# Attention 1's stream times the row sums in PSUM, eight raw FFN chunks, early dummies and reordered stages

## Chip, cores and metric

The kernel runs on all eight cores of one Trainium2 chip, each core with one batch element (128 tokens of width 128) of the same program. The metric is device time in microseconds of one execution, which is the time of the slowest core.

## What is computed

Two transformer layers on x (8, 128, 128), with a context of 120 rows per batch element:

```
x = x + cross_attention_16_heads(keys = values = ctx, queries = layernorm(x))      # attention 0, heads of 8
x = x + moe(layernorm(x))            # 2 shared and 16 routed experts of width 64, top 4, gelu
x = x + cross_attention_1_head(layernorm(x), ctx, mask)                            # attention 1
y = layernorm(x)
q, k, v = fff_q(y), fff_k(y), fff_v(y)   # tree of depth 4 picks 1 of 16 leaves, each a relu MLP of width 64
x = x + softmax(q @ k.T / sqrt(128)) @ v
```

The layer norms have no weights: (x - mean) / sqrt(var + 1e-5). The three feed-forward nets are computed for all leaves at once (24 chunks of 128 hidden rows, 8 for each net), and the leaves not taken are masked to zero.

## The kernel before

Each core works in one pass without loops over data. Every engine has its own list of instructions, written out by hand in the order in which it runs them, and semaphores tie the lists together. Nothing reorders them: an instruction that waits holds all behind it on its engine. A float32 matmul of the program is two instructions on TensorE, a transpose is one.

**Front (L382 to L398, L524 to L534).** Five dummy matmuls of zeros, 512 columns wide (`warm`, L514), run before the input lands. Then FOLD multiplies the query and key weights of attention 0, x0b (x less its mean) is transposed, rstd of layer norm 0, which POOL makes (L247) from ve0 (VectorE, L388), is spread over the partitions by a transpose (L531), and the query matmul follows (L534). VectorE scales the result to qT0 (L398).

**Attention 0 (L536 to L615).** Scores in four row tiles (L539), transposed scores (L544), VectorE's row maxima (`negative_max`), which `less_max(p)` subtracts in PSUM (L551), ScalarE's Exp (L306), then `denominators(p)` and `values(p)` (L558). WOC_P and CVO_P are small weight products. ScalarE copies woc (L309). POOL centres the down weights of the mixture of experts (`downc`, L262) from VectorE's `dsum` (L403).

**Router and experts (L616 to L663).** The stream x1c (128 columns and its mean in column 129) is transposed and copied to xcT[1] by ScalarE, behind aK (L316, L318). Products of the context for attention 1 lie between (aK, cB, VO). The logits go from xcT[1] to the router, VectorE scales xnT[1], and the up chunks follow. ScalarE loads the Gelu table, runs five Gelus, loads the Exp table.

**Attention 1 (L666 to L679, L335 to L341, L455 to L468).** After the exp, TensorE transposes p1 (L675), ScalarE copies p1T, TensorE multiplies p1T with the values, centred, with their mean as column 129 (`vom`), into MIX1. VectorE forms the stream x3c = MIX1 / row sum + x2c (L468), and TensorE transposes it (L684), ScalarE copies xcT[3] (L341). Meanwhile VectorE forms the mean square of x3c (L366) and POOL rstd(3) (L219). Dummies fill TensorE's waits.

**FFN (L687 to L764).** The first four up chunks are made from xcT[3], which is not normalized yet (`ffn_up_raw`, group 0), and VectorE multiplies them with rstd(3) afterwards (`scaled`, L479). All others use xnT[3] (`ffn_up`, L714). The node scores (L700) give `right` (L474), the tree's counts (L723) give `taken` (L482), the mask of leaves. Bias and relu of groups 1, 2 and 4 are ScalarE's (L347) with POOL multiplying by the mask (L289); groups 0, 3 and 5 are VectorE's (L487, L491). `ffn_down(g)` (L731) waits for each group. The self-attention at the end is woven between the last down products: SS (L756), P2T (L760), MIX2 (L764).

SyncE issues the loads at the start; the change touches no DMA.

Of the kernel before, what the change touches and what calls it, by code (L numbers as in the profile page):

```python
# [16 lines left out]
ALU = mybir.AluOpType  # L17
# [4 lines left out]
B, T, D = 8, 128, 128  # L22
# [12 lines left out]
BY_ACT = (1, 2, 4)  # L35
# [20 lines left out]
def build(nc: bass.Bass, x, ctxT, packv, packc, tree, up0, down0, w1, w2, leafb, out):  # L56
    stack = ExitStack()
    with stack:
# [64 lines left out]
        p1T = sb("p1T", [S2, T])  # L123

# [5 lines left out]
        scaled, biased = sb("scaled", [128, 4, T]), sb("biased", [128, NETS * CH, T])  # L130
# [34 lines left out]
        s_dmean, s_lsum, s_asum = sem("down_mean"), sem("exp_sum"), sem("attn1_sum")  # L165
# [19 lines left out]
        OT, DEN, CTXW, Y0, CTXP, VO = bank[5], bank[6], bank[4], bank[1], bank[7], bank[3]  # L185
        XT1, LOG, RB1, UP, GATE, Y1 = bank[1], bank[2], bank[6], (bank[5], bank[4], bank[1], bank[2], bank[3]), bank[6], bank[0]
        XT2, S1, P1T_P, MIX1 = bank[1], bank[2], bank[3], bank[4]
        XT3, RB3, NODE = bank[5], bank[6], bank[7]
# [26 lines left out]
        def _(pool):  # L215
# [34 lines left out]
            for p in range(PER):  # L250
# [11 lines left out]
            pool.tensor_tensor(downc[:, :, 0:D], down0_sb[:, :, :], downc[:, :, D:DM].broadcast_to([128, CHUNKS0, D]), ALU.subtract  # L262
                               ).then_inc(s_downc, 1)
# [6 lines left out]
            pool.wait_ge(s_cpr, 3)  # L270
            pool.wait_ge(s_mk, 2)
            pool.tensor_tensor(aKm[:, :], aK[:, :], mscale[:, :], ALU.mult).then_inc(s_mk, 1)
            pool.wait_ge(s_cpr, 5)
            pool.tensor_tensor(cmask0[:, :], cB[:, :], mscale[:, :], ALU.mult).then_inc(s_mk, 1)
            pool.tensor_scalar(vom[:, D:DM], vosum[:, :], 1.0 / D, None, ALU.mult).then_inc(s_vom, 1)
            pool.wait_ge(s_mk, 4)
            pool.tensor_tensor(cmask[:, :], cmask0[:, :], mneg[:, :], ALU.add).then_inc(s_mk, 1)
            pool.wait_ge(s_vom, 1)
# [5 lines left out]
            pool.tensor_scalar(x3full[:, :], xc[3][:, 0:D], xc[3][:, D:DM], None, ALU.add).then_inc(s_x3f, 1)  # L284
# [7 lines left out]
        def _(act):  # L292
# [27 lines left out]
            act.wait_ge(s_cp, 5)  # L320
# [538 lines left out]
```

## Time and profile before

| | |
|---|---|
| median of 3 timed runs | 46.17 us (46.16 to 46.3) |
| the profiled execution's own time | 45.68 us |
| its span on the slowest core (core 3) | 43.9 us |
| spans of the cores | 41.6 to 43.9 us |
| busy on core 3: TensorE, VectorE, ScalarE, POOL | 38.2, 22.7, 18.3, 16.3 us |
| dummies (L517), 19 of 512 columns | 6.3 us |

The profile shows one execution on the slowest core; the other cores can be asked for separately. The difference of the second and third line is what lies around the first and the last instruction. Busy time of TensorE counts dummies too, so the 38.2 us are not all work. In rows in order of time, the first column is the start in us from the start of the span, the second the time until the last of the group ends, the bracket at the end the idle time of that engine before the group and who ended it. `x2` counts instructions.

### The profile page before, as it was taken

The numbers are of one execution on the slowest core, as the hardware profiler recorded it, in microseconds if no ns is written. First come the engines' busy times: TensorE is split into PE (matmuls) and PEld (weight loads), VectorE is DVE, ScalarE is ACT, GpSimd is POOL, SyncE is SP. The second block draws the span as 40 slices with busy tenths as digits, with TensorE's granted clock in tenths as the row PEclk, the third lists the DMA queues.
The fourth block names the chain that finished last, engine by engine and source line by source line (L and its number), as shares of the span: only waits on it lengthen the run. The fifth ranks groups of instructions, "written<-read, shape, count | busy, mean of one in ns | idle before, by whom it ended". The sixth has DMA issues, their size and how long they took to land.

```text
span 43.9 us, 888 instructions; the slowest of 8 cores (41.6 to 43.9 us)
## 1 busy us (share of the span) xinstructions
PE 38.2 (87%) x323; PEld 29.0 (66%) x323; DVE 22.7 (52%) x60; ACT 18.3 (42%) x52; POOL 16.3 (37%) x43
## 2 busy tenths in 40 slices
PE   1998969999999997699999799999999999999400
PEld 1216643779778793699954152877999999995200
DVE  0025220599706453948971585256999993231310
ACT  0859600004890555899972321103892702006000
POOL 4997056000199018892005001900199580000000
PEclk9999999999999999999999999999999999999999
DMA  0123996999999999999810000000000000000001
GB/s 0 47 82 34 209 240 181 234 278 311 274 305 314 280 314 295 336 314 336 336 56 0 0 0 0 15 7 0 0 0 0 0 0 0 0 0 0 0 4 56
DMA packets 1503, 5.33 MB, mean 121 GB/s; under 512 B 175, under 2 KB 860, under 8 KB 1244
## 3 DMA queue, kind: packets, MB, share of 16 engines
q1 hardware_dynamic: 1356, 5.21, 40.7%
q10 hardware_dynamic: 144, 0.08, 0.6%
q8 instruction: 2, 0.03, 0.3%
q14 instruction: 1, 0.01, 0.1%
HBM read 5.22 MB, written 0.07 MB: 121 GB/s over the span
## 4 chain that ended last, share of the span: by engine, by line
PE 79%; DVE 6%; DMA 5%; issue 3%; ACT 2%; DVEq 0%
PE bank L729 13%; PE bank L714 11%; PE bank L640 5%; DMA xw<-in_x 5%; PE bank L558 5%; PE bank L655 5%; PE bank L539 5%; PE bank L517 4%; PE bank L544 4%; PE bank L551 3%; PE bank L690 2%; PE bank L534 2%; PE bank L525 2%; PE bank L595 1%; PE bank L764 1%
## 5 line engine op out<-in xcount | busy, mean ns | idle before, releaser
L517 PE MATMUL bank<-zero 128*128 128x512 f16 x19 | 6.3, 446 | 1.0 <-DVE zero L382 1.0
L289 POOL TENSOR_TENSOR hid<-biased,taken 128x512 f32<-128x512 f32 x3 | 3.9, 1284 | 3.8 <-ACT biased L347 3.7
L714 PE MATMUL bank<-x3nT,w_sb 128*128 128x128 f32 x40 | 5.2, 281 | 0.0
L347 ACT ACTIVATE biased<-bank,pc 128x128 f32<-128x128 f32 x12 | 3.4, 370 | 3.9 <-PE bank L714 3.9
L219 POOL TENSOR_TENSOR rstd<-ve,minushalf 128x1 f32<-128x1 f32 x3 | 1.7, 569 | 8.6 <-DVE ve L366 8.6
L714 PEld LDWEIGHTS bank<-x3nT,w_sb 128*128 128x128 f32 x40 | 4.7, 192 | 0.3 <-issue 0.2
L306 ACT ACTIVATE probT<-bank 120x512 f32<-120x512 f32 x4 | 2.3, 597 | 5.4 <-PE bank L551 5.3
L729 PE MATMUL bank<-hid,w_sb 128*128 128x128 f32 x32 | 3.7, 275 | 0.0
L729 PEld LDWEIGHTS bank<-hid,w_sb 128*128 128x128 f32 x32 | 3.7, 192 | 0.0
L491 DVE SCALAR_TENSOR_TENSOR hid<-biased,taken 128x512 f32<-128x512 f32 x3 | 3.5, 1166 | 0.1
L517 PEld LDWEIGHTS bank<-zero 128*128 128x128 f16 x19 | 2.1, 117 | 2.1 <-DVE zero L382 1.0
L378 DVE TENSOR_REDUCE negmax<-bank 128x4 bf16<-128x480 f32 x4 | 2.4, 650 | 2.1 <-PE bank L539 2.1
L640 PE MATMUL bank<-x1nT,up_sb 128*128 128x128 f32 x18 | 2.4, 279 | 0.7 <-DVE x1nT L374 0.7
L640 PEld LDWEIGHTS bank<-x1nT,up_sb 128*128 128x128 f32 x18 | 2.2, 194 | 0.9 <-issue 0.9
L544 PEld LDWEIGHTS bank<-qT,keys_by 32*120 32x120 f32 x32 | 2.0, 318 | 0.9 <-issue 0.9
L539 PE MATMUL bank<-keys_by,qT 32*128 32x480 f32 x8 | 2.0, 1083 | 0.4 <-DVE qT L398 0.4
L729 PE MATMUL bank<-w_sb,hid 128*128 128x128 f32 x16 | 2.3, 275 | 0.0
L262 POOL TENSOR_TENSOR downc<-down_sb,downc 128x1152 f32<-128x1152 f32 x1 | 2.1, 2130 | 0.1
L729 PEld LDWEIGHTS bank<-w_sb,hid 128*128 128x128 f32 x16 | 2.0, 191 | 0.0
L655 PE MATMUL bank<-downc,gated 128*128 128x129 f32 x16 | 2.0, 276 | 0.0
L260 POOL TENSOR_SCALAR downc<-dsum 128x9 f32<-128x9 f32 x1 | 0.3, 273 | 4.5 <-DVE dsum L403 4.5
L544 PE MATMUL bank<-qT,keys_by 32*120 32x128 f32 x32 | 1.9, 416 | 0.0
(177 smaller groups left out, 74.6 us busy)
## 6 DMA issues: line engine op xcount, KB each, us to landing
w_sb<-in_w SPq DMA_DIRECT2D x2, 1536.0 KB, 15.0
down_sb<-in_down SPq DMA_DIRECT2D x1, 576.0 KB, 6.0
up_sb<-in_up SPq DMA_DIRECT2D x1, 576.0 KB, 8.8
pc<-in_packc SPq DMA_DIRECT2D x1, 318.0 KB, 7.1
pv<-in_packv SPq DMA_DIRECT2D x1, 192.0 KB, 2.9
leafb_sb<-in_leafb SPq DMA_DIRECT2D x1, 192.0 KB, 9.3
xw<-in_x ACTq DMA_DIRECT2D x1, 74.0 KB, 2.2
ctxT_sb<-in_ctxT SPq DMA_DIRECT2D x1, 64.0 KB, 2.0
```

Source lines behind the costliest of these rows:

```text
L289: pool.tensor_tensor(hid[:, 4 * g:4 * g + 4, :], biased[:, 4 * g:4 * g + 4, :], taken_of(g), ALU.mult).then_inc(s_hp, 1)
L306: act.activation(probT[:, p, :], SCT[p][0:S2, :], ACT.Exp, scale=SCALE).then_inc(s_p, 1)
L347: last = act.activation(biased[:, k, :], FUP[g % 4][:, k % 4 * T:(k % 4 + 1) * T], ACT.Relu, bias=pc[:, C_B1 + k:C_B1 + k + 1])
L378: dve.tensor_reduce(negmax[:, p, :], SC[p][:, 0:GROUPS * S2].rearrange("t (j k) -> t j k", k=S2), AX.X, ALU.max, negate=True).then_inc(s_n ...
L491: dve.scalar_tensor_tensor(hid[:, 4 * g:4 * g + 4, :], biased[:, 4 * g:4 * g + 4, :], 0.0, taken_of(g), ALU.max, ALU.mult).then_inc(s_hv, 1)
L517: pe.matmul(where[:, :], zero[:, :].broadcast_to([128, 128]), zero[:, :].broadcast_to([128, 512]), start=True, stop=True)
L539: pe.matmul(SC[p][:, 0:GROUPS * S2], qT0[32 * p:32 * p + 32, :], keys_by[32 * p:32 * p + 32, :, :].rearrange("d j k -> d (j k)"), start=Tr ...
L544: pe.matmul(SCT[p][0:S2, j * T:(j + 1) * T], keys_by[32 * p:32 * p + 32, j, :], qT0[32 * p:32 * p + 32, :], start=(j == 0), stop=False, ti ...
L640: last = pe.matmul(UP[i][:, (c - c0) * T:(c - c0 + 1) * T], up0_sb[:, c * 128:(c + 1) * 128], src[:, :], start=True, stop=True)
L655: return pe.matmul(Y1[:, 0:DM], src[:, c, :], downc[:, c, :], start=first, stop=last)
L714: last = pe.matmul(FUP[g % 4][:, i * T:(i + 1) * T], w1_sb[:, c * 128:(c + 1) * 128], xnT[3][:, :], start=True, stop=True)
L729: return pe.matmul(FACC[net][:, 0:128], *((w, act) if net < 2 else (act, w)), start=start, stop=stop)
```

## The change

- **Attention 1** no longer divides by the row sums. VectorE writes the row sums on a diagonal (`diag`), and TensorE adds diag times x2c to p1T times the values in PSUM (Z), once more transposed (ZT). The stream x3c is thus larger by its row sum; layer norm 3 cancels the factor, with EPS times the squared sum in place of EPS (`epsden`). x3full on POOL divides by the sum. The transpose of x3c is gone: ScalarE copies xcT[3] from ZT.
- **Eight raw chunks** (groups 0 and 1) instead of four, scaled by VectorE in two instructions. ScalarE's group 1 reads the scaled chunks, and ScalarE and POOL do group 2 before group 1.
- **Early dummies** of 256, 128, 256 and 384 columns: after the first five, after FOLD, before the transpose of rstd, after the query matmul. VectorE makes x0b before ve0.
- **Reordered**: the groups of attention 0; woc's copy on VectorE; the centring in two parts around rstd(1); x1cT's copy ahead of aK's; VO's product behind the spread of rstd(1) and in the bank of the other context products; vo's copy behind the Gelus; the leaf copy behind xcT[2]; the places of SS and P2T among the last down products. Of the dummies in attention 1, one is left behind the transpose of p1 and none behind the product.

```diff
-BY_ACT = (1, 2, 4)
+BY_ACT = (2, 1, 4)
+RAW = 2
...
+            centre_down(0, 6)
             pool.wait_ge(s_pc, 16)
             rstd_of(1)
+            centre_down(6, CHUNKS0)
...
-            pool.tensor_scalar(x3full[:, :], xc[3][:, 0:D], xc[3][:, D:DM], None, ALU.add).then_inc(s_x3f, 1)
+            pool.wait_ge(s_ar, 1)
+            pool.tensor_scalar(x3full[:, :], xc[3][:, 0:D], xc[3][:, D:DM], p1rec[:, :], ALU.add, ALU.mult).then_inc(s_x3f, 1)
...
-            act.wait_ge(s_wocp, 1)
-            act.activation(woc[:, :], WOC_P[:, :], ACT.Copy).then_inc(s_woc, 1)
...
+            act.wait_ge(s_xcTp, 1)
+            act.activation(xcT[1][:, :], XT1[:, 0:T], ACT.Copy).then_inc(s_xcT, 1)
             act.wait_ge(s_cp, 4)
             act.activation(aK[:, :], CTXP[:, 0:S2], ACT.Copy).then_inc(s_cpr, 1)
-            act.wait_ge(s_xcTp, 1)
-            act.activation(xcT[1][:, :], XT1[:, 0:T], ACT.Copy).then_inc(s_xcT, 1)
             act.activation(cB[:, :], CTXP[:, 128:128 + S2], ACT.Copy).then_inc(s_cpr, 1)
-            act.wait_ge(s_cp, 5)
-            act.activation(vo[:, :], VO[0:S2, 0:D], ACT.Copy, accum_out=vosum[:, :]).then_inc(s_cpr, 1)
...
+            act.wait_ge(s_cp, 5)
+            act.activation(vo[:, :], CTXP[0:S2, 256:256 + D], ACT.Copy, accum_out=vosum[:, :]).then_inc(s_cpr, 1)
             act.activation(tiny[:, 2:3], tiny[:, 0:1], ACT.Exp)
...
-                act.wait_ge(s_fup, g)
+                if g < RAW:
+                    act.wait_ge(s_scaled, g + 1)
+                else:
+                    act.wait_ge(s_fup, g - RAW + 1)
...
-            dve.tensor_scalar(ve0[:, :], mv[:, 1:2], EPS, None, ALU.add).then_inc(s_ln0, 1)
-
             dve.tensor_scalar(x0b[:, 0:D], x_sb[:, :], mv[:, 0:1], None, ALU.subtract).then_inc(s_x0c, 1)
+            dve.tensor_scalar(ve0[:, :], mv[:, 1:2], EPS, None, ALU.add).then_inc(s_ln0, 1)
...
+            dve.wait_ge(s_wocp, 1)
+            dve.tensor_copy(woc[:, :], WOC_P[:, :]).then_inc(s_woc, 1)
...
             dve.wait_ge(s_asum, 1)
+            dve.tensor_scalar(diag[:, :], ident[:, :], p1sum[:, :], None, ALU.mult).then_inc(s_diag, 1)
+            dve.tensor_scalar(epsden[:, :], p1sum[:, :], EPS, None, ALU.mult).then_inc(s_epsden, 1)
             dve.reciprocal(p1rec[:, :], p1sum[:, :]).then_inc(s_ar, 1)
+            dve.wait_ge(s_epsden, 1)
+            dve.tensor_scalar(epsden[:, :], epsden[:, :], p1sum[:, :], None, ALU.mult).then_inc(s_epsden, 1)
...
-            dve.scalar_tensor_tensor(xc[3][:, :], MIX1[:, 0:DM], p1rec[:, :], xc[2][:, :], ALU.mult, ALU.add).then_inc(s_xc, 1)
+            dve.tensor_copy(xc[3][:, :], Z[:, 0:DM]).then_inc(s_xc, 1)
...
+            def scale_raw(g):
+
+                dve.wait_ge(s_raw, g + 1)
+                dve.wait_ge(s_rb3, 1)
+                dve.tensor_tensor(scaled[:, 4 * g:4 * g + 4, :], FUP[g][:, :].rearrange("p (c t) -> p c t", t=T),
+                                  rb3[:, None, :].broadcast_to([128, 4, T]), ALU.mult).then_inc(s_scaled, 1)
+
+            scale_raw(0)
             dve.wait_ge(s_cnt, 1)
             dve.tensor_scalar(taken[:, :, :].rearrange("p a t -> p (a t)"), NODE[:, 128:128 + NETS * T], pc[:, C_TH:C_TH + 1], None,
                               ALU.is_ge).then_inc(s_taken, 1)
+            scale_raw(1)
...
             warm(5)
+            warm(1, width=256)
...
+            warm(1, width=128)
             pe.wait_ge(s_id, 2)
             pe.wait_ge(s_x0c, 1)
             pe.transpose(X0T_P[:, 0:T], x0b[:, 0:D], ident[:, :]).then_inc(s_x0Tp, 1)
+            warm(1, width=256)
...
             pe.matmul(QT0_P[:, 0:T], wqk[:, :], x0T[:, :], start=True, stop=True).then_inc(s_qp, 1)
+            warm(1, width=384)
...
             less_max(1)
+            denominators(0)
             less_max(2)
-            denominators(0)
+            denominators(1)
+            less_max(3)
             values(0)
-            less_max(3)
-            denominators(1)
             values(1)
...
-            warm(2)
+            warm(1)
+            pe.wait_ge(s_diag, 1)
+            pe.matmul(ZT[:, 0:T], xc[2][:, 0:D], diag[:, :], start=True, stop=False)
             pe.wait_ge(s_aT, 1)
             pe.wait_ge(s_vom, 2)
-            pe.matmul(MIX1[:, 0:DM], p1T[:, :], vom[:, :], start=True, stop=True).then_inc(s_av, 1)
-
-
-            warm(2)
-            pe.wait_ge(s_xc, 3)
-            pe.transpose(XT3[:, 0:T], xc[3][:, 0:D], ident[:, :]).then_inc(s_xcTp, 1)
-            warm(2)
+            pe.matmul(ZT[:, 0:T], vom[:, 0:D], p1T[:, :], start=False, stop=True).then_inc(s_xcTp, 1)
+            pe.matmul(Z[:, 0:DM], diag[:, :], xc[2][:, :], start=True, stop=False)
+            pe.matmul(Z[:, 0:DM], p1T[:, :], vom[:, :], start=False, stop=True).then_inc(s_av, 1)
...
-            ffn_up_raw(0, 1)
+            ffn_up_raw(0, 4).then_inc(s_raw, 1)
+            ffn_up_raw(4, 6)
             pe.wait_ge(s_r, 3)
             pe.transpose(RB3[:, 0:T], rstd[:, 3:4].broadcast_to([T, 128]), ident[:, :]).then_inc(s_rb, 1)
-            ffn_up_raw(1, 4).then_inc(s_raw, 1)
+            ffn_up_raw(6, 8).then_inc(s_raw, 1)
...
-            ffn_up(1)
+            ffn_up(2)
             leaf_counts()
-            ffn_up(2)
             ffn_up(3)
...
-            ffn_down(4, 0, 3)
+            ffn_down(4, 0, 2)
             pe.wait_ge(s_q, 1)
             pe.wait_ge(s_k, 1)
             pe.matmul(SS[:, 0:T], qT[:, :], kT[:, :], start=True, stop=True).then_inc(s_ss, 1)
-            ffn_down(4, 3, 4)
-            ffn_down(5, 0, 3)
+            ffn_down(4, 2, 4)
+            ffn_down(5, 0, 2)
             pe.wait_ge(s_se, 1)
             pe.transpose(P2T_P[:, 0:T], p2[:, :], ident[:, :]).then_inc(s_spT, 1)
-            ffn_down(5, 3, 4)
+            ffn_down(5, 2, 4)
```

## Rows read from the trace of the kernel before

**Rows 1.** The page of core 3: shares of the chain that ended last.

```profile
PE 79%; DVE 6%; DMA 5%; issue 3%; ACT 2%; DVEq 0%
```

**Rows 2.** The list of cores: span and granted clock.

```profile
core 0: 43.4 us, clock 1.000
core 1: 41.6 us, clock 1.000
...
core 3: 43.9 us, clock 1.000
```

**Rows 3.** The line of the dummies, core 3: ns min/median/max, first and last start.

```profile
L517 PE MATMUL bank<-zero x19: 378/381/634, 1.0 to 27.3; 128*128 128x512 f16 x19
```

**Rows 4.** Order of time, core 3, TensorE in the first 10 us.

```profile
3.49 0.77 PE L525 MATMUL bank<-xw,wqt 128*128 128x128 f32 x2 [0.19 <-ACT wqt L295]
...
4.99 0.77 PE L534 MATMUL bank<-x0T,wqk 128*128 128x128 f32 x2
...
6.14 1.98 PE L539 MATMUL bank<-keys_by,qT 32*128 32x480 f32 x8 [0.38 <-DVE qT L398]
...
7.90 1.93 PE L544 MATMUL bank<-qT,keys_by 32*120 32x128 f32 x32
```

**Rows 5.** Order of time, core 1: the same, and the node scores.

```profile
4.90 0.46 PE L534 MATMUL bank<-x0T,wqk 128*128 128x128 f32 x2
...
5.74 1.09 PE L539 MATMUL bank<-keys_by,qT 32*128 32x480 f32 x8 [0.39 <-DVE qT L398]
...
6.65 1.05 PE L544 MATMUL bank<-qT,keys_by 32*120 32x128 f32 x32
...
26.47 0.42 PE L700 MATMUL bank<-x3nT,pc 128*45 128x128 f32 x2
```

**Rows 6.** The line L595 (WOC_P) on core 3, then on core 0.

```profile
L595 PE MATMUL bank<-center,pv x2: 408/468/528, 10.2 to 10.6; 128*128 128x129 f32 x2
...
L595 PE MATMUL bank<-center,pv x2: 275/302/329, 10.0 to 10.2; 128*128 128x129 f32 x2
```

**Rows 7.** Order of time, core 3, from attention 1's exp to the normalized chunks.

```profile
25.16 0.28 DVE L459 TENSOR_REDUCE p1sum<-p 128x1 f32<-128x120 f32 x1 [0.46 <-ACT p L337]
...
25.54 0.28 ACT L339 ACTIVATE p1T<-bank 120x128 f32<-120x128 f32 x1 [0.42 <-PE bank L675]
...
26.47 0.35 DVE L468 SCALAR_TENSOR_TENSOR x3c<-bank,p1rec,x2c 128x129 f32<-128x129 f32 x1 [0.32 <-PE bank L679]
...
27.57 0.49 PE L690 MATMUL bank<-x3cT,w_sb 128*128 128x128 f32 x2
...
28.77 0.42 PE L700 MATMUL bank<-x3nT,pc 128*45 128x128 f32 x2
...
29.12 1.16 PE L714 MATMUL bank<-x3nT,w_sb 128*128 128x128 f32 x8
```

**Rows 8.** Order of time, core 3: VectorE's x0b, POOL's rstd(0).

```profile
3.65 0.28 DVE L390 TENSOR_SCALAR x0b<-xw,mv 128x128 f32<-128x128 f32 x1
...
3.89 0.56 POOL L247 TENSOR_TENSOR rstd<-ve,minushalf 128x1 f32<-128x1 f32 x1 [0.20 <-DVE ve L388]
```

**Rows 9.** Order of time, core 3: ScalarE's copies in the router stage.

```profile
16.18 0.27 ACT L316 ACTIVATE aK<-bank 128x120 f32<-128x120 f32 x1 [0.54 <-PE bank L618]
...
16.34 0.27 ACT L318 ACTIVATE x1cT<-bank 128x128 f32<-128x128 f32 x1
```

**Rows 10.** The tile hid on core 3 (ns min/median/max), and the first down products.

```profile
L289 POOL TENSOR_TENSOR hid<-biased,taken x3: 1152/1210/1490, 31.6 to 34.9; 128x512 f32<-128x512 f32 x3
L491 DVE SCALAR_TENSOR_TENSOR hid<-biased,taken x3: 930/1037/1532, 31.8 to 35.6; 128x512 f32<-128x512 f32 x3
...
34.38 3.74 PE L729 MATMUL bank<-hid,w_sb 128*128 128x128 f32 x32
```

**Rows 11.** Order of time, core 3: kT and the last scores.

```profile
38.15 0.29 DVE L500 COPY kT<-bank 128x128 f32<-128x128 f32 x1 [1.54 <-PE bank L729]
...
38.62 0.43 PE L756 MATMUL bank<-kT,qT 128*128 128x128 f32 x2
```

More of the change, by code:

```diff
@@ L129, in build @@
         rb3 = sb("rb3", [128, T])
-        scaled, biased = sb("scaled", [128, 4, T]), sb("biased", [128, NETS * CH, T])
+        scaled, biased = sb("scaled", [128, 4 * RAW, T]), sb("biased", [128, NETS * CH, T])
         hid = sb("hid", [128, NETS * CH, T])
@@ L340, in _ @@
             act.wait_ge(s_xcTp, 3)
-            act.activation(xcT[3][:, :], XT3[:, 0:T], ACT.Copy).then_inc(s_xcT, 1)
+            act.activation(xcT[3][:, :], ZT[:, 0:T], ACT.Copy).then_inc(s_xcT, 1)
             def bias_relu(g):
-                act.wait_ge(s_fup, g)
+                if g < RAW:
+                    act.wait_ge(s_scaled, g + 1)
+                else:
+                    act.wait_ge(s_fup, g - RAW + 1)
                 for k in range(4 * g, 4 * g + 4):
-                    last = act.activation(biased[:, k, :], FUP[g % 4][:, k % 4 * T:(k % 4 + 1) * T], ACT.Relu,
+                    last = act.activation(biased[:, k, :], scaled[:, k, :] if g < RAW else FUP[g % 4][:, k % 4 * T:(k % 4 + 1) * T], ACT.Relu,
                                           bias=pc[:, C_B1 + k:C_B1 + k + 1])
@@ L365, in mean_square @@
                 dve.wait_ge(s_xc, i)
-                dve.tensor_tensor_reduce(square[:, :], xc[i][:, 0:D], xc[i][:, 0:D], 1.0 / D, EPS, ALU.mult, ALU.add,
+                if i == 3:
+                    dve.wait_ge(s_epsden, 2)
+                dve.tensor_tensor_reduce(square[:, :], xc[i][:, 0:D], xc[i][:, 0:D], 1.0 / D, epsden[:, :] if i == 3 else EPS, ALU.mult, ALU.add,
                                          ve[:, i:i + 1]).then_inc(s_ve, 1)
@@ L387, in _ @@
             dve.wait_ge(s_ln0, 2)
+            dve.tensor_scalar(x0b[:, 0:D], x_sb[:, :], mv[:, 0:1], None, ALU.subtract).then_inc(s_x0c, 1)
             dve.tensor_scalar(ve0[:, :], mv[:, 1:2], EPS, None, ALU.add).then_inc(s_ln0, 1)
-            dve.tensor_scalar(x0b[:, 0:D], x_sb[:, :], mv[:, 0:1], None, ALU.subtract).then_inc(s_x0c, 1)
             dve.wait_ge(s_same, 3)
@@ L494, in _ @@
             dve.wait_ge(s_scaled, 1)
-            hidden(0, scaled[:, :, :])
+            hidden(0, scaled[:, 0:4, :])
             for g in BY_DVE[1:]:
-                dve.wait_ge(s_fup, g)
+                dve.wait_ge(s_fup, g - RAW + 1)
                 hidden(g, FUP[g % 4][:, :].rearrange("p (c t) -> p c t", t=T))
@@ L513, in _, with warm @@
         def _(pe):
-            def warm(count, where=bank[7]):
+            def warm(count, where=bank[7], width=512):
                 for _ in range(count):
-                    pe.matmul(where[:, :], zero[:, :].broadcast_to([128, 128]), zero[:, :].broadcast_to([128, 512]), start=True,
+                    pe.matmul(where[:, 0:width], zero[:, :].broadcast_to([128, 128]), zero[:, :].broadcast_to([128, width]), start=True,
                               stop=True)
@@ L617, in _ @@
             pe.matmul(CTXP[:, 0:S2], pc[:, C_AQ:C_AQ + 128], kT1[:, :], start=True, stop=True).then_inc(s_cp, 1)
-            pe.matmul(CTXP[:, 128:128 + S2], pc[:, C_BQ:C_BQ + 1].broadcast_to([128, 128]), kT1[:, :], start=True, stop=True
-                      ).then_inc(s_cp, 1)
             pe.wait_ge(s_id, 2)
@@ L623, in _ @@
             pe.transpose(XT1[:, 0:T], xc[1][:, 0:D], ident[:, :]).then_inc(s_xcTp, 1)
-            pe.wait_ge(s_cpr, 2)
-            pe.matmul(VO[0:S2, 0:D], vT1[:, :], pc[:, C_AO:C_AO + 128], start=True, stop=False)
-            pe.matmul(VO[0:S2, 0:D], pc[:, C_BO1:C_BO1 + 1].broadcast_to([D, S2]), ident[:, :], start=False, stop=True
+            pe.matmul(CTXP[:, 128:128 + S2], pc[:, C_BQ:C_BQ + 1].broadcast_to([128, 128]), kT1[:, :], start=True, stop=True
                       ).then_inc(s_cp, 1)
@@ L631, in _ @@
             pe.transpose(RB1[:, 0:T], rstd[:, 1:2].broadcast_to([T, 128]), ident[:, :]).then_inc(s_rb, 1)
+            pe.wait_ge(s_cpr, 4)
+            pe.matmul(CTXP[0:S2, 256:256 + D], vT1[:, :], pc[:, C_AO:C_AO + 128], start=True, stop=False)
+            pe.matmul(CTXP[0:S2, 256:256 + D], pc[:, C_BO1:C_BO1 + 1].broadcast_to([D, S2]), ident[:, :], start=False, stop=True
+                      ).then_inc(s_cp, 1)
             def moe_up(i, src):
```

41 lines of the change are left out of this document (19 added, 22 removed).

## The prediction

> **What bounds the kernel now.** I read the page first, then the list of cores, then the chain of waits, then single stages in order of time. The chain gives TensorE 79% of the span [rows 1], so the time is TensorE's queue and the hand-overs that interrupt it. The list of cores shows what the page of one core can't: core 0 takes 43.4 us, core 3 43.9, but core 1 only 41.6 [rows 2] (six cores are like the first two, core 4 is like core 1). They run the same program on as much data. So the next question was where cores 3 and 1 part.
>
> They part in the first 11 us, by the clock. The page prints full clock for the whole span, but durations tell the level: a dummy of 512 columns takes 0.63 us at the start and 0.38 later [rows 3]. The query matmul of L534 runs at 2.4 GHz on core 1 (0.46 us for two) and at 1.2 on core 3 (0.77); so do the scores (1.09 against 1.98 us) and the transposed scores (1.05 against 1.93) [rows 4, 5]. In L595 core 3 is still low (468 ns), core 0 is high (302) [rows 6]. So core 1 rose before 4.9 us, by a shortened transpose near 4.3, core 0 after its last low matmul, near 9.7, and core 3 after 10.3. What TensorE did before: on all cores dummies to 3.3 us, a wait of 0.19 for FOLD's operand, FOLD, two transposes and the query matmul with short waits between, a hole of 0.38 while VectorE makes qT, then scores without a hole. The late cores rose 3.5 us or more into that unbroken stretch. Later nothing differs: the node scores start 2.3 us apart on the two cores [rows 5, 7], and the cores end as far apart.
>
> The measured time is the slowest core's. The profiled execution took 45.68 us with a span of 43.9: 1.8 lies around it. The timed runs have a median of 46.17, 0.49 more. I read part of that as a core whose clock rises later still.
>
> **The front.** Four dummies are added, of 256, 128, 256 and 384 columns, and VectorE makes x0b before ve0. The first dummy lies in the wait before FOLD, the last in the wait for qT: neither costs. The second stands between FOLD and the transpose of x0b, which follow closely: 128 columns are 0.11 us at 1.2 GHz, about 0.25 with a weight load that nothing covers. The third waits with the transpose of rstd. For that one VectorE's order decides: ve0 (128x1) lets x0b start 0.07 us after it; a 128x128 instruction holds the next for most of its 0.28, about 0.22. So ve0 comes 0.22 us later, POOL's rstd ends at 4.67, not 4.45 [rows 8], and the transpose and all behind it move by that. The two delays overlap. Front without help from the clock: +0.22 us, bounds 0 and +0.5.
>
> **Attention 0's order.** Between the maxima and the last denominators stand the same groups of eight matmuls in another order, and the last Exp waits for as many of them as before: 0, bounds -0.1 and +0.1. The copy of woc goes from ScalarE to VectorE, delays dsum, and is covered by VectorE's wait before the reciprocal (without that cover it costs its 0.28). The centring on POOL is split around rstd(1); its second part, a third of the work, delays POOL's masks by 0.7 us, and they are needed over 3 us later. 0.
>
> **Router stage.** x1cT is copied before aK instead of after it, and VO's two products leave the queue ahead of the logits. The copy stood 0.16 us behind aK's start [rows 9], so the logits come about 0.1 us sooner; the spread of rstd doesn't move, but x1nT waits on VectorE for the logits' maximum and follows. -0.08, bounds -0.17 and 0. VO's products (0.43 us) then run while TensorE waits 0.75 for x1nT. The copy of vo goes behind the Gelus, ahead of the Exp table load; the leaf copy goes behind x2cT. The 1.26 us that ScalarE idles before attention 1's exp covers both. POOL's centred values wait for vo, with time to spare. 0.
>
> **Attention 1.** Now, on core 3: the row sum on VectorE at 25.16, p1T 25.54, x3c 26.47, first raw chunk 27.57 [rows 7]. After: the diagonal starts at 25.47 (0.28, as any 128x128), the first half of ZT at 25.80 and the second at 26.02, since two float32 instructions follow at 0.11 each. ScalarE copies at 26.50, raw chunks start at 26.83: 0.74 us sooner. But Z stands two products behind ZT, so x3c is copied at 26.97, and its mean square, POOL's rstd, the spread and x3nT follow 0.42 us later than now. TensorE fills that with eight raw chunks instead of four. The node scores, which stood behind the raw chunks, move only from 28.77 to 29.03, and four normalized chunks (1.1 us of queue) [rows 7] are gone behind them. If TensorE alone bound the rest, the first down product would come 0.8 us sooner, at 33.6 instead of 34.38 [rows 10].
>
> **The FFN's feed.** VectorE scales eight chunks: one more instruction of 0.67 us, between taken and hidden(0). From the node scores, at today's distances: counts 30.47, taken 30.85, scaling 31.38, biased 31.96, hid 32.68. VectorE's hid takes 0.93 to 1.53 us, the long one beside POOL's own long one of 1.49 (shortest 1.15) [rows 10]. So hid(0) is ready between 33.6 and 34.2; I take 33.9, for a partial overlap, and the down product starts 0.1 behind it. Attention 1 and FFN together: -0.35, bounds -0.8 and 0.
>
> The Trainium skill ("SBUF — State Buffer", section Who interferes with whom) says that a VectorE instruction with two SBUF inputs and a POOL instruction that reads SBUF exclude each other, the loser blocking for the whole instruction. The 1.53 beside 1.49 shows both slowed by some tenths, and not a block as long as an instruction. By the rule hid(0) and POOL's next one would run one behind the other, the second down group would wait too, and this term would be about 0.
>
> **The end.** The last scores and transpose go one chunk earlier. But kT's copy ends at 38.44, 0.18 before SS starts now [rows 11], so SS can't come sooner by more than some hundredths: TensorE waits 0.2 there, and the chunk that stood ahead of it now stands ahead of v. +0.20, bounds 0 and +0.25.
>
> **Sum without the clock**: 0.22 - 0.08 - 0.35 + 0.20 = -0.01 us; all bounds at once -1.1 and +0.9.
>
> **What the clock adds.** Its bounds are the cores: nothing, or the 2.3 us between cores 3 and 1. The dummies fill the holes; what stays is some 0.2 us before the scores. If that works, no core goes through all scores at 1.2 GHz. That all rise at 4.3 isn't certain: core 3 missed there with the work of core 4. I take the slowest core to rise halfway through the scores. Against core 1 it then loses 0.40 us up to their start (6.14 against 5.74) and half of 0.89, together 0.85. So 45.68 - 2.3 + 0.85 - 0.01 = 44.22 for the profiled execution; of the 0.49 by which the timed median stood above it I keep 0.2. Case A, the forecast: **44.4 us** (43.5 to 45.0).
>
> **Rivals.**
> *B, half an effect.* The stretch stays broken by the transposes and the waits around them, and only the slowest rises move, by 1.8 us, a third of the way from 9.7 to 4.3. Each us of rise costs (43.4 - 41.6) / (9.7 - 4.3), about 0.33 us [rows 2], so -0.6: 45.55 us. For it: nearly the same work made two cores rise and six not, so the gate is close to its edge. Against: every hole is addressed.
> *C, no effect on the slowest core.* One late core in eight is enough. 46.17 - 0.01 = 46.16.
> *D, slower: the dummies stand in the way.* Place: between FOLD, the transposes and the query matmul. The four are 1024 columns, 0.85 us at 1.2 GHz. The other terms make -0.23, so it decides as soon as more than 0.37 us of dummies and late rstd lies on the path (0.23 and the 0.14 of measurement), with no sooner rise. With all their columns there: 46.17 - 0.23 + 0.85 = 46.8 us. For it: the front is later by rows in any case. Against: two dummies lie in waits that are longer than they are.
> *E*, that ZT waits for the diagonal and gains nothing: the diagonal ends at 25.75 and p1T at 25.82 [rows 7], side by side, so no case of its own.
>
> **Chances.** A 0.43, B 0.25, C 0.18, D 0.14. The range holds A with its bounds, B and C: 43.5 to 46.3. The measurement tells 0.3%, 0.14 us, from no change, so "same" is 46.03 to 46.31. A, B and a third of C are faster: 0.74. Some 0.4 of C is the same: 0.08. The rest of C and D are slower: 0.18.
>
> **What would show it.** Spans of all cores within 1 us of each other; scores near 1.1 us on most cores, L595's at 302 ns on each. The query matmul near 5.2 us on a core that is still slow there. After attention 1's exp: the first raw chunk 0.7 us sooner, x3nT 0.4 later, the first down product 0.35 sooner with hid(0) as its releaser. A wait of 0.2 before SS. I am wrong on the main point if some core still runs all transposed scores at 416 ns, and wrong on the rest if the distance from exp to first down product grows.

## The result, and the profile after

The changed kernel takes 47.43 us (median of five runs, 47.36 to 47.51) against 46.16 us of the kernel before (46.10 to 46.30). The ratio is 1.033, 95% interval 1.027 to 1.039: slower, and outside the range of 43.5 to 46.3. The profiled execution took 47.43 us with a span of 45.4, the one before 45.68 with 43.9. In the runs below a ratio with its interval compares fast executions alone (about 1.5% from the quickest of their kernel at most), a median is that of all executions, and e4, e7 and c2 have one fast execution each and so no ratio.

The page of the changed kernel's slowest core, core 3, first the head, then the shares of the chain:

```profile
span 45.4 us, 903 instructions; the slowest of 8 cores (43.0 to 45.4 us)
PE 39.0 (86%) x327; PEld 29.3 (65%) x327; DVE 24.3 (54%) x65; ACT 18.0 (40%) x51; POOL 16.4 (36%) x44
...
PE 72%; DVE 13%; issue 5%; ACT 3%; DVEq 0%
```

TensorE's share of the chain fell from 79% [rows 1] to 72%, and VectorE's rose from 6% to 13%. VectorE is on the path now, in a place where it wasn't.

The list of cores of the changed kernel:

```profile
core 0: 44.0 us, clock 1.000
core 1: 45.3 us, clock 0.987
core 2: 43.2 us, clock 0.986
core 3: 45.4 us, clock 0.987
core 4: 43.9 us, clock 1.000
```

Before, six of eight cores were near the slowest [rows 2]. Now two are (cores 1 and 3, 45.3 and 45.4), the others stand between 43.0 and 44.1. The 0.987 is no low clock during the work: on core 3 the granted clock is 1.00 in every stretch up to 44 us and 0.58 behind it, when TensorE is done. Its scores, which take 1.98 us, stand in a stretch that also prints 1.00, so the level early on is read from durations. So the cores did spread out, but even the quickest takes nearly as long as most took before. Two things have to be told apart: what the clock gave, and what the rest of the change cost.

**Where the time went.** I measured the distances between fixed instructions on all cores. Behind attention 0's reciprocal (VectorE's, of the denominators) they agree on all cores of a kernel to 0.02 us, so they don't depend on where the clock rose. This table comes from rows in order of time; the distances in its first column are those of a core whose scores already run at 2.4 GHz (before: core 1; changed: core 2; e7: core 6), and "exp" is attention 1's Exp on ScalarE.

| us | scores to attention 0's reciprocal | reciprocal to x1nT | x1nT to exp | exp to first raw chunk | exp to x3nT | exp to first down product | down product to output |
|---|---|---|---|---|---|---|---|
| before | 5.50 | 4.01 | 7.18 | 2.84 | 3.55 | 9.64 | 7.15 |
| changed | 5.80 | 3.95 | 7.18 | 2.16 | 4.09 | 10.61 | 7.47 |
| e7, below | 5.50 | 3.95 | 7.18 | 2.16 | 4.09 | 9.33 | 7.15 |

From the slowest core before to the slowest after: start of the scores 6.14 to 6.24, +0.10; attention 0 +0.23 (7.39 to 7.62, at the low clock); router -0.06; attention 1 and FFN +0.96; end +0.33. The sum is +1.56, and the spans differ by 1.5. The +0.96 is the centre of the case. The changed kernel's core 2, in order of time, from the raw chunks to the first down product:

```profile
24.98 1.60 PE L710 MATMUL bank<-x3cT,w_sb 128*128 128x128 f32 x12
25.10 0.29 DVE L483 COPY x3c<-bank 128x129 f32<-128x129 f32 x1 [0.42 <-PE bank L705]
...
26.91 0.29 DVE L384 TENSOR_TENSOR x3nT<-x3cT,bank 128x128 f32<-128x128 f32 x1 [1.13 <-PE bank L718]
...
27.25 0.42 PE L721 MATMUL bank<-x3nT,pc 128*45 128x128 f32 x2
...
29.60 0.68 DVE L496 TENSOR_TENSOR scaled<-bank,rb 128x512 f32<-128x512 f32 x1
...
30.09 1.16 POOL L296 TENSOR_TENSOR hid<-biased,taken 128x512 f32<-128x512 f32 x1 [3.21 <-ACT biased L355]
...
30.20 1.59 DVE L507 TENSOR_TENSOR biased<-scaled,pc 128x512 f32<-128x512 f32 x1
31.67 2.72 POOL L296 TENSOR_TENSOR hid<-biased,taken 128x512 f32<-128x512 f32 x2 [0.42 <-ACT biased L355]
31.83 1.55 DVE L511 SCALAR_TENSOR_TENSOR hid<-biased,taken 128x512 f32<-128x512 f32 x1
...
33.43 3.84 PE L750 MATMUL bank<-hid,w_sb 128*128 128x128 f32 x32 [1.30 <-DVE hid L511]
```

Read the last five lines together. POOL's product with the mask starts at 30.09. VectorE's bias of group 0 starts 0.11 behind it and takes 1.59 us, where the scaling above takes 0.68 for the same shape. POOL's next product starts at 31.67, VectorE's hid(0) 0.16 behind it, and it takes 1.55. TensorE waits 1.30 us for that. Before, the first down product had no wait in its row at all [rows 10]: TensorE's own queue of normalized chunks decided when it started. The prediction had named this distance, from exp to the first down product, as the sign of being wrong on the rest if it grew; it grew from 9.64 to 10.61.

### The profile page after: what moved, and what is told of

Its sections match the earlier page's. It is cut to its first block, busy times and chain, and to the rows that moved or that the text cites. A ratio compares the mean times of both kernels' runs of the same rounds, so it can differ in the third digit from the quotient of the medians.

```text
span 45.4 us, 903 instructions; the slowest of 8 cores (43.0 to 45.4 us)
## 1 busy us (share of the span) xinstructions
PE 39.0 (86%) x327; PEld 29.3 (65%) x327; DVE 24.3 (54%) x65; ACT 18.0 (40%) x51; POOL 16.4 (36%) x44
## 4 chain that ended last, share of the span: by engine, by line
PE 72%; DVE 13%; issue 5%; ACT 3%; DVEq 0%
PE bank L750 12%; PE bank L537 8%; PE bank L582 5%; PE bank L661 5%; PE bank L676 5%; PE bank L563 4%; PE bank L710 4%; PE bank L568 4%; DVE biased L507 4%; DVE hid L511 3%; PE bank L575 3%; PE bank L735 2%; PE bank L546 2%; PE bank L557 1%; ACT probT L313 1%
## 5 line engine op out<-in xcount | busy, mean ns | idle before, releaser
L537 PE MATMUL bank<-zero 128*128 128x512 f16 (+3 forms) x18 | 6.4, 458 | 1.0 <-DVE zero L392 1.0
L735 PE MATMUL bank<-x3nT,w_sb 128*128 128x128 f32 x32 | 4.3, 283 | 0.0
L735 PEld LDWEIGHTS bank<-x3nT,w_sb 128*128 128x128 f32 x32 | 3.8, 191 | 0.3 <-issue 0.2
L355 ACT ACTIVATE biased<-bank,pc 128x128 f32<-128x128 f32 x8 | 2.3, 362 | 3.9 <-PE bank L735 3.9
L266 POOL TENSOR_TENSOR downc<-down_sb,downc 128x768 f32<-128x768 f32 (+1 forms) x2 | 2.3, 1158 | 0.1
L710 PE MATMUL bank<-x3cT,w_sb 128*128 128x128 f32 x16 | 2.2, 281 | 0.0
L710 PEld LDWEIGHTS bank<-x3cT,w_sb 128*128 128x128 f32 x16 | 2.0, 194 | 0.1
```

The lines of the kernel that those rows point to most:

```text
L537: pe.matmul(where[:, 0:width], zero[:, :].broadcast_to([128, 128]), zero[:, :].broadcast_to([128, width]), start=True, stop=True)
L710: done = pe.matmul(FUP[c // 4][:, c % 4 * T:(c % 4 + 1) * T], w1_sb[:, c * 128:(c + 1) * 128], xcT[3][:, :], start=True, stop=True)
L735: last = pe.matmul(FUP[g % 4][:, i * T:(i + 1) * T], w1_sb[:, c * 128:(c + 1) * 128], xnT[3][:, :], start=True, stop=True)
```

## The experiments

Two theories. **L (late feed)**: the two long VectorE instructions are each held for most of a POOL instruction, since both read two operands from SBUF; that, and not the mathematics of attention 1, makes the loss. Its rival **S (stream)**: the raw chunks and the extra products simply make x3nT late, and the rest follows. Beside them the smaller questions: do the dummies bring or cost, what does attention 0's order cost, and the end's. The kernel before is run on the same chip each time, and ratios are against it.

**The changed kernel again.**

> The changed kernel itself, as the control for the others on this chip. The kernel before measured differently in the two calls so far (46.16 and 45.77 us), so differences of tenths have to be read on one chip. Expected 1.5 to 2 us above the kernel before, 10.6 us from attention 1's exp to the first down product and 7.5 from there to the output on every core.

47.43 us against 46.12, 1.030 (1.025 to 1.035). The loss repeats on another chip. The slowest core's span is 45.2 to 45.5 us in its executions, 44.2 to 44.4 in most of the kernel before.

**The changed kernel without its four dummies.**

```diff
-            warm(1, width=256)
...
-            warm(1, width=128)
...
-            warm(1, width=256)
...
-            warm(1, width=384)
```

> The changed kernel without its four early dummies; nothing else differs. Theory 1 (the dummies make the clock of the late cores rise sooner, the loss lies elsewhere): the slowest cores keep the low clock through the transposed scores and beyond, as before the change, and the kernel gets slower than the changed one by 0.3 to 0.8 us, so 47.7 to 48.2. Theory 2 (the dummies stand in the way and are the loss): it gets faster, 46.6 to 47.2. Theory 3 (no effect on the slowest core): 47.3 to 47.5.

47.52 us (47.31 to 47.74), 1.036 (1.030 to 1.043). The interval overlaps the control's: 0.09 us apart by the medians, 0.3 by the ratios, on two chips. So the dummies as changed bring little here, and taking them out brings nothing back. They aren't the loss: case D of the prediction falls.

**Only the front of the change, on the kernel before.** The four dummies, and x0b ahead of ve0.

```diff
             warm(5)
+            warm(1, width=256)
...
+            warm(1, width=128)
...
+            warm(1, width=256)
             pe.wait_ge(s_r0, 1)
...
+            warm(1, width=384)
...
-            dve.tensor_scalar(ve0[:, :], mv[:, 1:2], EPS, None, ALU.add).then_inc(s_ln0, 1)
             dve.tensor_scalar(x0b[:, 0:D], x_sb[:, :], mv[:, 0:1], None, ALU.subtract).then_inc(s_x0c, 1)
+            dve.tensor_scalar(ve0[:, :], mv[:, 1:2], EPS, None, ALU.add).then_inc(s_ln0, 1)
```

> The kernel before with the four dummies and x0b ahead of ve0, nothing else of the change. Theory 1 (dummies help): 45.4 to 45.9 us against 46.16. Theory 2 (they delay): 46.3 to 46.9. Theory 3 (no effect): within 0.15 us of the kernel before. In all theories the part from attention 1's exp to the end is as in the kernel before: 9.6 us from the exp to the first down product.

45.53 against 45.77 us, 0.994 (0.989 to 0.998): a gain, and a small one. The list of cores of its profiled execution:

```profile
core 1: 41.8 us, clock 1.000
core 2: 43.7 us, clock 1.000
...
core 5: 43.6 us, clock 1.000
core 6: 41.6 us, clock 1.000
```

Six cores stand at 41.6 to 42.5, where six stood at 43.4 or more before. But two cores are still late, and the time is theirs.

**Attention 0 in its old order**, the rest as changed.

```diff
             less_max(1)
+            less_max(2)
             denominators(0)
-            less_max(2)
+            values(0)
+            less_max(3)
             denominators(1)
-            less_max(3)
-            values(0)
             values(1)
```

> The changed kernel with TensorE's order in attention 0 as before (less_max(2) ahead of the first denominators). Theory A (in the new order TensorE waits for the first Exp with less_max(2) still to do, and that wait is on the path): the distance from the start of the scores to the product L632 falls from 6.09 to 5.8 us on a core with high clock, and the time falls by 0.3 to about 47.1. Theory B (the order is free and the 0.3 us of this stage are VectorE's copy of woc): no change.

46.94 us, 1.024 (1.019 to 1.030), where the control has 1.030 (1.025 to 1.035); the intervals overlap, so the gain is read from the stage. The distance from the scores to the reciprocal is back at 5.50, with VectorE's copy of woc left as changed. Here is why, in the rows of core 2 in order of time, first of the changed kernel:

```profile
8.34 0.39 PE L575 MATMUL bank<-identh,negmax 128*120 128x128 f16 x4
...
9.01 0.43 PE L582 MATMUL bank<-probT,ones 120*32 120x128 f32 x8 [0.28 <-ACT probT L313]
9.36 0.43 PE L575 MATMUL bank<-identh,negmax 128*120 128x128 f16 x4
...
9.83 1.32 ACT L313 ACTIVATE probT<-bank 120x512 f32<-120x512 f32 x2 [0.47 <-PE bank L575]
...
11.70 0.96 DVE L417 RECIPROCAL rden<-bank 128x128 f32<-128x128 f32 x1 [0.88 <-PE bank L582]
```

and of e3:

```profile
8.15 0.94 PE L575 MATMUL bank<-identh,negmax 128*120 128x128 f16 x8
...
9.02 0.42 PE L582 MATMUL bank<-probT,ones 120*32 120x128 f32 x8
...
11.21 0.96 DVE L417 RECIPROCAL rden<-bank 128x128 f32<-128x128 f32 x1 [0.58 <-PE bank L582]
```

In the old order the second `less_max` fills the time in which ScalarE makes the first Exp, and TensorE starts the denominators as Exp ends. In the new order TensorE waits 0.28 us for that Exp with `less_max(2)` still to do, and ScalarE then idles 0.47 for it. That is the +0.29 (5.50 to 5.80), on every core whose scores already run at 2.4 GHz.

**Two operands in SBUF, or one.** Group 0's scaled chunks, the biased ones of VectorE's groups, stay in PSUM, where the up chunks came from; values and instructions are the same. To keep the banks free of conflicts, `ffn_up(5)` stands ahead of `ffn_up(4)` and waits for hid(0).

```diff
-                dve.tensor_tensor(scaled[:, 4 * g:4 * g + 4, :], FUP[g][:, :].rearrange("p (c t) -> p c t", t=T),
+                dve.tensor_tensor(FUP[0][:, :].rearrange("p (c t) -> p c t", t=T) if g == 0 else scaled[:, 4 * g:4 * g + 4, :], FUP[g][:, :].rearrange("p (c t) -> p c t", t=T),
...
-                dve.tensor_tensor(biased[:, 4 * g:4 * g + 4, :], src, pc[:, C_B1 + 4 * g:C_B1 + 4 * g + 4, None].broadcast_to([128, 4, T]),
+                dve.tensor_tensor(src, src, pc[:, C_B1 + 4 * g:C_B1 + 4 * g + 4, None].broadcast_to([128, 4, T]),
...
-                dve.scalar_tensor_tensor(hid[:, 4 * g:4 * g + 4, :], biased[:, 4 * g:4 * g + 4, :], 0.0, taken_of(g), ALU.max, ALU.mult
+                dve.scalar_tensor_tensor(hid[:, 4 * g:4 * g + 4, :], src, 0.0, taken_of(g), ALU.max, ALU.mult
...
+                if g == 0:
+                    pe.wait_ge(s_hv, 1)
...
+            ffn_up(5)
             ffn_up(4)
-            ffn_up(5)
```

> The changed kernel with VectorE's biased (groups 0, 3, 5) and the scaled chunks of group 0 written in place in PSUM, so that no VectorE instruction of this stage has two inputs in SBUF; up chunks of group 5 go ahead of group 4's, since bank 0 is held until hid(0) is made. Theory P (VectorE and POOL exclude each other when VectorE reads two SBUF operands: biased(0) of 1.59 us is 0.68 of work behind POOL's hid): biased takes about 0.68 us and hid 0.7 to 0.95 in all three groups, the first down product comes 1.0 to 1.3 us sooner after attention 1's exp (9.4 to 9.6 instead of 10.6), and the time falls by about 1 us to 46.4. Theory Q (VectorE has simply too many instructions there, each slower): biased(0) stays well over 1 us and the time falls by less than 0.3.

46.40 us (five executions at 46.38 to 46.84, one at 45.26) against 45.77 of the kernel before, so 1.014 times it by the medians, where the changed kernel stands at 1.03: about 0.7 us less. From exp to first down product it takes 9.85 instead of 10.61, on every core, and the end is 0.10 shorter. In order of time, e4's core 5:

```profile
30.41 1.16 POOL L296 TENSOR_TENSOR hid<-biased,taken 128x512 f32<-128x512 f32 x1 [3.22 <-ACT biased L355]
30.52 0.69 DVE L507 TENSOR_TENSOR bank<-bank,pc 128x512 f32<-128x512 f32 x1
...
31.24 0.69 DVE L511 SCALAR_TENSOR_TENSOR hid<-bank,taken 128x512 f32<-128x512 f32 x1
```

The same neighbour, the same offset of 0.11 us, and the bias takes 0.69 instead of 1.59, hid(0) 0.69 instead of 1.55. The tile hid in e4's slowest core (ns min/median/max):

```profile
L296 POOL TENSOR_TENSOR hid<-biased,taken x3: 1153/1158/1159, 32.2 to 36.2; 128x512 f32<-128x512 f32 x3
L511 DVE SCALAR_TENSOR_TENSOR hid<-bank,taken x3: 691/692/692, 33.1 to 35.7; 128x512 f32<-128x512 f32 x3
```

Beside [rows 10] the spread is gone on both engines: POOL's 1490 too was no work of its own. x3nT is no sooner (4.09), so 0.76 us of this stage was spent in the two holds. One of the two, hid(0)'s, was there before the change as well, so this isn't yet the part of the loss that the change brought; the next run tells that.

**Only four raw chunks**, the new attention 1 kept.

```diff
-BY_ACT = (2, 1, 4)
-RAW = 2
+BY_ACT = (1, 2, 4)
+RAW = 1
...
-            scale_raw(1)
-            ffn_up_raw(4, 6)
-            ffn_up_raw(6, 8).then_inc(s_raw, 1)
-            ffn_up(2)
+            ffn_up(1)
             leaf_counts()
+            ffn_up(2)
```

> The changed kernel with four raw chunks and the groups in the order of before (ScalarE and POOL do 1, 2, 4). Theory P (the loss of the FFN is the extra VectorE instruction, which pushes biased(0) behind POOL's hid, where it is locked out): biased(0) is 0.68 us again, the first down product comes 10.0 us after the exp instead of 10.6, but not at the 9.64 of before, since x3nT stays 0.54 later than before the change. Time 0.6 us under the changed kernel. Theory R (the late x3nT alone is the loss, since all waits for the node scores): 10.6 stays.

46.77 against 46.12 us, 1.015 (1.010 to 1.021); exp to first down product 10.04. In order of time, core 0:

```profile
29.58 0.68 DVE L506 TENSOR_TENSOR biased<-scaled,pc 128x512 f32<-128x512 f32 x1
...
30.07 2.78 POOL L296 TENSOR_TENSOR hid<-biased,taken 128x512 f32<-128x512 f32 x2 [3.21 <-ACT biased L355]
30.30 1.53 DVE L510 SCALAR_TENSOR_TENSOR hid<-biased,taken 128x512 f32<-128x512 f32 x1
```

Without the second scaling the bias starts ahead of POOL's product and takes 0.68; only hid(0) is held, as in the kernel before. So the second scaling cost 0.57 us in this stage (10.61 against 10.04), by putting the bias 0.6 us later, behind POOL. Of the loss of 0.97 that is the larger part, and it is L's. The remaining 0.40 (10.04 against 9.64) stands beside an x3nT that is 0.54 later, as S has it, and beside the hold of hid(0), which now decides when the first down group is ready; no run parts the two.

**The end in its old places.**

```diff
-            ffn_down(4, 0, 2)
+            ffn_down(4, 0, 3)
...
-            ffn_down(4, 2, 4)
-            ffn_down(5, 0, 2)
+            ffn_down(4, 3, 4)
+            ffn_down(5, 0, 3)
...
-            ffn_down(5, 2, 4)
+            ffn_down(5, 3, 4)
```

> The changed kernel with the last scores and the last transpose in their places of before (after three of the last groups' four chunks). If moving them sooner only makes TensorE wait for kT, the distance from the first down product to the output falls from 7.47 to 7.15-7.25 us and the time by 0.25. If the 0.3 us come from elsewhere (the hid groups arriving late), it stays at 7.47.

47.34 us, 1.028 (1.022 to 1.034). The profile shows the end 0.23 shorter (7.24 against 7.47), the medians only 0.09, which is inside the spread of the runs. The remaining 0.09 of the end over before isn't the places'. In e4 and e5, which keep the new places and have a quicker feed, the end is 0.10 shorter than in the changed kernel, and in e7 it is 7.15. So it seems to go with the late feed; no run changes that alone.

**All repairs in one.** Dummies and the new attention 1 kept, attention 0 and the end in their old order, biases in PSUM (the edits of e3, e6 and e4), and the second scaling ahead of `taken`, shown here. Beside e4, the scaling's place is what brings exp to first down product from 9.85 to 9.33: e3 and e6 left that distance at 10.61.

```diff
             scale_raw(0)
+            scale_raw(1)
             dve.wait_ge(s_cnt, 1)
...
-            scale_raw(1)
```

> The changed kernel with attention 0's order and the tail as before, VectorE's bias and group 0's scaling in place in PSUM, and both raw groups scaled ahead of taken. Kept of the change: the dummies, the product on the diagonal, eight raw chunks, the router stage. Theory P says that no hid or bias instruction of VectorE waits for POOL: 0.69 us each, the first down product 9.5 us after the exp, output 7.15 after that. Time 1.7 us under the changed kernel and 0.3 to 0.5 under the kernel before. If something else bound the FFN stage, the first down product stays at 9.8 or later and the time at or above the kernel before.

> The combined kernel again, as the control for the next two. Stage distances as in its first run (first down product 9.33 us after attention 1's exp, output 7.15 later), time 45.1 to 45.5 us; the slowest cores are those whose clock is low through the scores and the transposed scores. An execution without such a core takes about 43.7.

45.24 us on one chip (six executions, 43.67 to 45.49), 45.36 on another (twelve, 43.62 to 45.48), against 46.12 and 46.14: about 0.8 less than the kernel before, by the medians. Core 6 of the first, in order of time:

```profile
28.09 0.67 DVE L496 TENSOR_TENSOR scaled<-bank,rb 128x512 f32<-128x512 f32 x1
...
29.60 2.27 POOL L296 TENSOR_TENSOR hid<-biased,taken 128x512 f32<-128x512 f32 x2 [3.21 <-ACT biased L355]
...
29.93 0.69 DVE L511 SCALAR_TENSOR_TENSOR hid<-bank,taken 128x512 f32<-128x512 f32 x1
...
31.67 3.74 PE L752 MATMUL bank<-hid,w_sb 128*128 128x128 f32 x32
```

hid(0) is there at 30.62, a microsecond before TensorE comes to it, and the first down product has no wait: TensorE's queue is the bound again, and exp to first down product is 9.33, now 0.31 less than before. That is what the ZT form and the eight raw chunks are worth here once the feed is on time, taking it that biases in PSUM would give the kernel before nothing in this stage, since its down product had no wait; that wasn't run.

One execution of each set took 43.67 and 43.62 us, with slowest cores at 41.7 and 41.6; the others had one at 43.2 or more. So in nearly every execution some core is still late. In the list of cores of c2:

```profile
core 3: 41.4 us, clock 1.000
core 4: 43.4 us, clock 1.000
...
core 7: 43.2 us, clock 1.000
```

**The same with wider dummies, and with none.** 384, 128, 384 and 640 columns instead of 256, 128, 256 and 384; then all four taken out.

```diff
-            warm(1, width=256)
+            warm(1, width=384)
...
-            warm(1, width=256)
+            warm(1, width=384)
...
             warm(1, width=384)
+            warm(1, width=256)
```

> The combined kernel with wider early dummies: 384 columns ahead of FOLD instead of 256, 384 instead of 256 ahead of the spread of rstd, 640 instead of 384 behind the query matmul, so that the hole of 0.27 us ahead of the scores is filled too. Theory 1a (the remaining holes keep the clock of some cores low until after the scores): most executions have no core that runs the transposed scores low, 43.7 to 44.3 us. Theory 1b (the last rise doesn't hang on these holes, but on where the transposes and weight loads leave the array unused, or on something not in the program): 45.1 to 45.6, the wider dummies costing up to 0.2.

> The combined kernel without the four early dummies (x0b stays ahead of ve0). If the dummies are worth in this kernel what they were in the kernel before (0.65%), it is slower than the combined one by 0.2 to 0.4 us: its slowest core in most executions is 0.3 to 0.5 us later. If they are worth nothing (they moved the changed kernel by 0.1 between two chips), within 0.1 of it.

Wider: 43.96 us (six executions, 43.95 to 44.12), 0.965 (0.961 to 0.968). None: 45.86 us (twelve, 45.37 to 46.19), 1.001 (0.995 to 1.006). So what the repaired change is worth without the dummies isn't settled: the stage distances say 0.37 us less, the medians 0.28 less (45.86 against 46.14), the ratio nothing, and the late cores differ from execution to execution. Between medians on this chip the dummies as changed are worth 0.50 us, the wider ones 1.90. In order of time, TensorE on a late core of c2 (core 4):

```profile
5.63 0.53 PE L537 MATMUL bank<-zero 128*128 128x384 f16 x1
...
6.22 1.98 PE L563 MATMUL bank<-keys_by,qT 32*128 32x480 f32 x8
...
7.98 1.93 PE L568 MATMUL bank<-qT,keys_by 32*120 32x128 f32 x32
```

and on the slowest core of e8 (core 7):

```profile
5.58 0.74 PE L537 MATMUL bank<-zero 128*128 128x384 f16 x2
...
6.25 1.41 PE L564 MATMUL bank<-keys_by,qT 32*128 32x480 f32 x8
...
7.48 1.04 PE L569 MATMUL bank<-qT,keys_by 32*120 32x128 f32 x32
```

On c2's core 4 all scores run at 1.2 GHz, and the last dummy ends 0.06 us before them. On e8's slowest core the clock rises within the first scores (1.41, between 1.09 and 1.98), and all transposed scores run high (1.04, as [rows 5]). The scores start only 0.03 us later. Two things differ before them, more columns and no gap ahead of the scores (the last dummy runs up to 6.32), and no run parts them. The list of cores of e8 has its ends at 41.1 and 42.0:

```profile
core 0: 41.1 us, clock 1.000
...
core 7: 42.0 us, clock 0.989
```

**Only the front, with the wider dummies, on the kernel before.**

> The kernel before with x0b ahead of ve0 and the wider dummies of the last combined kernel (384, 128, 384 and 640 columns), nothing else of the change. If the holes at the front are what keeps the clock of the late cores low, no core runs the transposed scores low here either, and the slowest core ends with the others: 44.1 to 44.4 us. The last combined kernel took 43.96, so the rest of the change, mended, is then worth 0.2 to 0.4 us (router stage 0.06, first down product 0.31 sooner after the exp). If the effect needs the rest of the change too, it stays at 45.3 to 46.

44.33 against 46.05 us, 0.962 (0.956 to 0.967, of the four quicker executions); the slowest core is at 42.1 to 42.5 in these four and at 43.7 in two, with 45.57 and 45.54 us. So most of the gain needs the front alone, with wider dummies than the change had. What the stretch lacks on the late cores of those two executions stays open.

## Why the prediction was wrong

**The two answers it needed.** The forecast of 44.4 us was -1.45 for the clock, -0.3 for the timed median above the profiled execution, and -0.01 for the rest. Measured, the clock gave some tenths (e2 0.24, c2 against e9 0.50), and the rest cost 1.56 from slowest to slowest core. Of the miss of 3.0 us the rest is the larger part, 1.57. It is what made the kernel slower, but only because the clock's gain failed too: with that gain as forecast, 46.17 - 1.45 - 0.3 + 1.56 makes 45.98, still under the kernel before.

**The FFN's feed** is the step that failed: "hid(0) is ready between 33.6 and 34.2; I take 33.9". I put biased(0) at its short duration without asking what POOL does then, and gave hid(0) a partial overlap. From node scores to the end of hid(0) that made 4.87 us (29.03 to 33.9); the rows above have 6.13 (27.25 to 33.38). Both VectorE instructions read two operands from SBUF, both come just behind a POOL product, and both are held: 1.59 - 0.68 = 0.91 and 1.55 - 0.69 = 0.86 us. The first puts the start of hid(0) 4.58 us behind the node scores instead of 3.65, the second makes hid(0) 0.33 longer than I had it: together the 1.26 that is missing. The term for attention 1 and FFN was -0.35 with bounds -0.8 and 0; it measured +0.96.

Of the Trainium skill ("SBUF — State Buffer", section Who interferes with whom) I said that the durations before spoke against a block as long as an instruction. They didn't. In the kernel before, core 3 in order of time:

```profile
31.61 2.78 POOL L289 TENSOR_TENSOR hid<-biased,taken 128x512 f32<-128x512 f32 x2 [3.20 <-ACT biased L347]
...
31.84 1.53 DVE L491 SCALAR_TENSOR_TENSOR hid<-biased,taken 128x512 f32<-128x512 f32 x1
```

The first of the two POOL products took 1.21 us. hid(0) started at 31.84, ended at 33.37, and so waited 0.84 of its 1.53 if its work is 0.69, up to 32.68, which is 0.14 before POOL's end at 32.82. The two holds of the changed kernel's core 2 end just as far before POOL's (31.11 against 31.25, 32.69 against 32.83). The 1490 in [rows 10] is POOL's second product, from 32.9: 1152 of work and 0.34 of waiting for that hid(0). e4 agrees with the rule too: with one operand in PSUM nothing is held (0.69). I read two lengthened durations as two engines that slow each other, where they were two waits in turn. Even so I priced the rule at "about 0": I applied it to hid(0) and forgot biased(0), which the second scaling moves behind POOL's start.

**Attention 0's order**, priced at 0 because the last Exp waits for as many matmuls as before, cost 0.29 on every core whose scores ran at the high clock (e3), outside the bounds of 0.1. I counted the work ahead of the last Exp, not the wait that the work filled.

**The stream.** The raw chunks came 0.68 us sooner (0.74 predicted) and x3nT 0.54 later (0.42 predicted). Right in mechanism. That normalized chunks are gone from TensorE's queue also holds, but it counts only with the feed on time: e7's -0.31.

**Router**: -0.06, predicted -0.08. **The end**: +0.33, predicted +0.20 with a bound of 0.25; its places are 0.23 of it (e6).

**The front.** On a core at the low clock the query matmul came at 5.09, 0.10 later, and the scores at 6.24 against 6.14; I had taken +0.22. rstd's transpose does come 0.25 later (4.76 against 4.51), but it isn't what qT waits for: its spread is ready at 5.55, the query matmul ends at 5.86. That matmul starts 0.15 and 0.14 us behind the end of x0T's copy, before and after, and this copy is 0.11 later; 0.05 of that is the input, which landed later in this execution.

**The clock**: case A failed, and what came lies between B and C. Two of eight cores still ran all transposed scores low, which the prediction named as the sign of being wrong on its main point. On those two the last dummy had ended shortly before the scores, so every hole was addressed, and that didn't suffice. A took for granted that filled holes are enough on every core; no row of before said how wide the filling must be. On the slowest core the scores to the reciprocal took 7.62 us against 7.39; less the 0.29 of the order that is 0.06 of gain, near C, whose ground was that one late core in eight is enough. By the medians the dummies gave 0.24 (e2), under half of B's 0.6. e8 shows the rest: the same places, half as many columns again, and no core ends after 42.1 us in any of six executions. In e10 the same dummies left one core late in two of six.

**Chances.** "Slower" had 0.18, mostly D and a part of C. D named the dummies; they weren't it (e1). No rival had the feed of the FFN as the path, though rows 10 held the evidence.

## What to carry to other kernels

When a change puts one more instruction ahead of a chain on VectorE, ask which POOL instruction each of the later ones will now start behind, and how many operands of each lie in SBUF; an operand left in PSUM took the wait away here, at the price of a bank that is held longer. Before regrouping TensorE's queue, look at what fills each of its waits, not at how much stands ahead of the last one. And on eight cores the time is the slowest core's: read the cores' spread first, and put dummies wide enough that no core is late, since a gain on seven of them is worth nothing.

## What the runs showed of the hardware

- Two engines excluded each other instead of sharing: a VectorE instruction with two SBUF operands took 1.59 and 1.55 us behind a POOL product of 1.16, and 0.69 with one of them in PSUM, at the same place (e4). The hold ended 0.14 us before the recorded end of the POOL product in all three cases that were worked out.
- TensorE's clock rose at different times on cores with the same work: in the traced execution of c2 two cores ran all scores low (slowest 43.4 us), and in another execution no core ended after 41.6. With 512 more columns of zeros among the waits before the scores (e8) no late core was left in six executions, for 0.03 us of delay, and that was worth 1.4 us, over 3% of the time; on the kernel before (e10) two executions of six still had one.
- Without the four dummies the repaired program took from 45.37 to 46.19 us in twelve executions, with the wider ones (e8) 43.95 to 44.12 in six: the spread between executions goes with the late cores too.
